# One transformer layer on image patches: output product, second normalisation and up product moved into the attention before, tokens taken three chunks ahead

## The diff under test

The tokens are taken for chunk c+3 and not c+2, all six pieces behind the up product. The output product of c-1 stands in the second and third step of the attention and not in the last, so that residual, statistics and normalisation of c-1 come in the middle of VectorE's list, and GpSimd's power behind the third mask. The up product uses the banks far[0], far[1], score[1] and value_bank, and not dense. ScalarE does the first normalisation between the two halves of the gelus. The final sum is written over `xn[1]` and stored from there.

```diff
-TURN_AT, TOKENS_AT = 11, 22
+TURN_AT, POWER_AT = 11, 2
-    out_banks, v_banks = [dense[1], far[1]], [score[1], near]
-    turn_banks = [[near, value_bank], [value_bank, score[0]]]
+    out_banks, v_banks = dense, [score[0], near]
+    turn_banks = [[near, value_bank], dense]
-    up_banks = [far[0], far[1], dense[0], dense[1]]
+    up_banks = [far[0], far[1], score[1], value_bank]
...
# sync, body
             if ffn:
+                load_h(c - 1)
                 spread_shares(c - 1)
             if attend:
                 load_guard(c)
-            if prefetch:
-                load_x(c + 3, c + 2)
-            if ffn:
-                load_h(c - 1)
-            if front:
-                store_h(c + 1)
             if late:
                 store(c - 2)
+            if prefetch:
+                load_x(c + 4, c + 3)
+            if norm:
+                store_h(c + 2)
...
# tensor
                 if there(n - 4):
-                    pe.wait_ge(out_ready.sem, out_ready.count(n - 4, 1))
+                    pe.wait_ge(xn_lo_done[1].sem, xn_lo_done[1].all(n - 4))
...
-        def project_out(b, u, attend, front):
-
-            if u == 0 and there(b - 1):
-                pe.wait_ge(out_ready.sem, out_ready.all(b - 1))
-            if u == 1 and attend:
-                pe.wait_ge(exp_far.sem, exp_far.count(b + 1, 14))
+        def project_out(b, u):
+
+            if there(b - 1):
+                pe.wait_ge(out_ready.sem, out_ready.count(b - 1, u + 1))
+            else:
+                pe.wait_ge(h_ready.sem, h_ready.count(b + 3, u + 1))
...
# tensor, body
-            if tok:
-                tokens(m, 0)
-                tokens(m, 1)
...
                     scores_t(c, i)
-                    if tok and i == 2:
-                        tokens(m, 2)
                     scores_t_near(c, i, front)
-                    if ffn and i == G - 1:
-                        project_out(b, 0, attend, front)
-                        project_out(b, 1, attend, front)
+                    if ffn and i in (1, 2):
+                        project_out(b, i - 1)
...
+            if ffn:
+                turn_ffn(b)
+            if front:
+                project_v(n, 0, 0)
+                project_v(n, 0, 1)
+            if ffn:
+                for k in range(KH):
+                    ffn_up(b, k, attend)
             if tok:
-                for piece in range(3, 6):
+                for piece in range(6):
                     tokens(m, piece)
             if front:
-                project_v(n, 0, 0)
-            if ffn:
-                turn_ffn(b, attend)
-            if front:
-                project_v(n, 0, 1)
+                project_v(n, 1, 0)
+                project_v(n, 1, 1)
             if tok:
                 turn_tokens(m)
-            if ffn:
-                for k in range(KH):
-                    ffn_up(b, k, tok)
-            if front:
-                project_v(n, 1, 0)
-                project_v(n, 1, 1)
...
# scalar, body
+            if ffn:
+                split_turned(1, b)
+            if front:
+                keep_v(n, 0)
+            if ffn:
+                gelus(b, range(G_SLOTS))
+            if norm:
+                normalise_front(c + 2)
+            if ffn:
+                gelus(b, range(G_SLOTS, KH))
             if tok:
                 keep_turned_h(m, 0)
                 keep_turned_h(m, 1)
...
# vector, body
-            if front:
-                rotate(n, 0)
-                split_qk(n, 0)
-                middle_part(n, 0)
-                last_part(n, 0)
-                rotate(n, 1)
-                split_qk(n, 1)
             if ffn:
                 residual(b)
                 stats_of(1, h1, range(TILES))
                 moments_of(1, b)
             if front:
-                middle_part(n, 1)
+                rotate(n, 0)
+                split_qk(n, 0)
             if ffn:
                 normalise(b)
             if front:
+                middle_part(n, 0)
+                last_part(n, 0)
+            if ffn:
+                split_turned(1, b)
+            if norm:
+                dve.wait_ge(h_ready.sem, h_ready.all(c + 2))
+                stats_of(0, h_new, range(TILES))
+                moments_of(0, c + 2)
+            if front:
+                rotate(n, 1)
+                split_qk(n, 1)
+            if norm:
+                shift_front(c + 2)
+            if front:
+                middle_part(n, 1)
                 last_part(n, 1)
             if ffn:
-                split_turned(1, b)
-            if tok:
-                dve.wait_ge(h_ready.sem, h_ready.all(m))
-                stats_of(0, h_new, range(TILES))
-                moments_of(0, m)
-            if ffn:
-                split_g(b, 0)
-            if tok:
-                shift_front(m)
-            if ffn:
-                for pair in range(2, KH, 2):
+                for pair in range(0, KH, 2):
                     split_g(b, pair)
...
# gpsimd, body
             if tok:
-                split_x(m, 0)
-                split_x(m, 1)
+                split_x(c + 3, 0)
+                split_x(c + 3, 1)
             if attend:
                 for i in range(G):
                     mask(c, i)
-            if ffn:
-                power(1, b)
-            if tok:
-                power(0, m)
+                    if ffn and i == POWER_AT:
+                        power(1, c - 1)
+            elif ffn:
+                power(1, c - 1)
+            if norm:
+                power(0, c + 2)
...
# ahead of the loop, tensor
+        for piece in range(6):
+            tokens(2, piece)
+        turn_tokens(2)
```

More of the change, by code:

```diff
@@ L482, in store, with body @@
             sp.wait_ge(out_ready.sem, value)
-            sp.dma_start(dst.rearrange("t p d -> p t d"), h1[:, :, :]).then_inc(out_stored.sem, 16)
-        def body(c, attend=True, front=True, tok=True, prefetch=True, ffn=True, late=True):
+            sp.dma_start(dst.rearrange("t p d -> p t d"), xn[1][:, :, :]).then_inc(out_stored.sem, 16)
+        def body(c, attend=True, front=True, norm=True, tok=True, prefetch=True, ffn=True, late=True):
             if ffn:
+                load_h(c - 1)
                 spread_shares(c - 1)
@@ L503, in _ @@
         load_x(1, 0)
+        store_h(0)
         load_x(2, 1)
         load_stack(0, -1)
-        store_h(0)
+        store_h(1)
+        load_x(3, 2)
         body(0, ffn=False, late=False)
@@ L509, in _ @@
         body(2)
-        with sp.Fori(3, CHUNKS - 3) as c:
+        with sp.Fori(3, CHUNKS - 4) as c:
             body(c)
[L512 to L516, removed]
+        body(CHUNKS - 4, prefetch=False)
+        body(CHUNKS - 3, prefetch=False, tok=False)
+        body(CHUNKS - 2, prefetch=False, tok=False, norm=False)
+        body(CHUNKS - 1, prefetch=False, tok=False, norm=False, front=False)
+        body(CHUNKS, prefetch=False, tok=False, norm=False, front=False, attend=False)
+        body(CHUNKS + 1, prefetch=False, tok=False, norm=False, front=False, attend=False, ffn=False)
         sp.wait_ge(out_stored.sem, out_stored.all(CHUNKS - 1))
@@ L529, in tokens @@
                 if there(n - 4):
-                    pe.wait_ge(out_ready.sem, out_ready.count(n - 4, 1))
+                    pe.wait_ge(xn_lo_done[1].sem, xn_lo_done[1].all(n - 4))
                 elif there(n - 1):
[L532 to L538, removed]
+                    pe.wait_ge(h_ready.sem, h_ready.all(n - 1))
             steps = [(k, a, b) for k in range(KF) for a, b in ((x_hi, w["tok_hi"]), (x_lo, w["tok_hi"]), (x_hi, w["tok_lo"]))]
@@ L555, in turn_tokens, with turn_ffn @@
                     mm.then_inc(tok_done.sem, 1)
-        def turn_ffn(b, attend):
+        def turn_ffn(b):
             pe.wait_ge(xn_done[1].sem, xn_done[1].all(b))
-            if attend:
-                pe.wait_ge(o_ready.sem, o_ready.all(b + 1))
             for k in range(KD):
+                pe.wait_ge(h1_ready.sem, h1_ready.count(b, k + 1))
                 for t in range(TILES):
@@ L570, in turn_front @@
             pe.wait_ge(xn_done[0].sem, xn_done[0].all(n))
+            if there(n - 1):
+                pe.wait_ge(v_ready.sem, v_ready.all(n - 1))
+            if there(n - 3):
+                pe.wait_ge(gelu_done.sem, gelu_done.all(n - 3))
             for k in range(KD):
@@ L597, in project_v @@
                 if image == 0:
-                    pe.wait_ge(exp_far.sem, exp_far.all(n - 1))
+                    pe.wait_ge(o_ready.sem, o_ready.all(n - 1))
                 else:
@@ L618, in scores @@
                     pe.wait_ge(exp_far.sem, exp_far.all(c - 1))
-            if f == 1:
                 pe.wait_ge(v_ready.sem, v_ready.count(c, 2))
-            if f == 2 and there(c - 2):
-                pe.wait_ge(gelu_done.sem, gelu_done.count(c - 2, 6))
+            if f == 1 and there(c - 2):
+                pe.wait_ge(gelu_done.sem, gelu_done.count(c - 2, 7))
             if f >= 4:
@@ L727, in project_out, with ffn_up @@
```

(128 more changed lines are left out.)

3 lines of the change are left out of this document (removed).

## The computation

```python
def _layernorm(x, axis=-1, eps=1e-05): ...
def attn(x):                                   # 16 heads of 16, latent 64, rotary on half, causal
    q_lat, k_lat, v_lat = (x @ Wq_down), (x @ Wk_down), (x @ Wv_down)   # each (b, t, 16, 64)
    q_c, q_e = q_lat @ Wq_up_c, q_lat @ Wq_up_e
    k_c, k_e = k_lat @ Wk_up_c, k_lat @ Wk_up_e
    v = v_lat @ Wv_up
    q = concat([q_c, rope(q_e)]); k = concat([k_c, rope(k_e)])
    att = softmax(where(causal, q @ k.T / sqrt(16), -inf))
    return (att @ v).reshape(b, t, 256) @ Wc
def ffn(x):                                    # weights are sign(w) times the row's mean of |w|
    return gelu(x @ bw1.T + b1) @ bw2.T + b2   # 256 -> 1024 -> 256
h = patches(x) @ W                             # x (64, 3, 224, 224), patch 16: (64, 196, 768) @ (768, 256)
h = h + attn(_layernorm(h))
h = h + ffn(_layernorm(h))                     # (64, 196, 256), fp32
```

## Baseline

| | before |
|---|---|
| measured, median of 3 | 1790.8 us (1787.74 to 1791.18) |
| the profiled execution, its own time | 1796.01 us |
| its span in the trace | 1794.3 us |
| PE (TensorE) busy | 1625.1 us, 91% |
| DVE (VectorE) busy | 1473.4 us, 82% |
| ACT (ScalarE) busy | 1016.9 us, 57% |
| POOL (GpSimd) busy | 599.6 us, 33% |
| mean granted TensorE clock | 0.973 |

### One profiled run, no edit

How to read it: one execution, slowest core, us unless ns; L and a number is a source line. 1 busy time by engine, 2 the same in 40 slices (tenths; PEclk the granted TensorE clock), 3 DMA queues, 4 the chain that set the end, 5 groups by cost and what they waited for, 6 DMA issues and landing times.

```text
span 1794.3 us, 48133 instructions
## 1 busy us (share of the span) xinstructions
PE 1625.1 (91%) x15648; PEld 1471.3 (82%) x15648; DVE 1473.4 (82%) x3174; ACT 1016.9 (57%) x2109; POOL 599.6 (33%) x647
## 2 busy tenths in 40 slices
PE   6667999999999999999999999999999999999874
PEld 6656888888888888888888888888888888888764
DVE  4556888889988888899888888998888889988843
ACT  0243666556656665566566655665666556656441
POOL 1132343334323433343234333432343334322220
PEclk9878999999999999999999999999999999999887
DMA  5234345444444454444444545444345444443411
GB/s 204 95 100 133 106 145 152 146 144 126 125 139 112 139 149 145 143 129 123 140 111 138 150 146 148 126 121 141 103 144 150 146 143 126 126 118 104 118 34 36
DMA packets 130894, 229.79 MB, mean 128 GB/s; under 512 B 34878, under 2 KB 113312, under 8 KB 119840
## 3 DMA queue, kind: packets, MB, share of 16 engines
q1 hardware_dynamic: 130848, 229.18, 43.1%
HBM read 149.22 MB, written 65.03 MB: 119 GB/s over the span
## 4 chain that ended last, share of the span: by engine, by line
PE 49%; issue 15%; DVE 13%; DMA 9%; ACT 5%; POOL 3%; SPq 2%; DVEq 1%; ACTq 0%; POOLq 0%
PE dense L542 11%; PE dense L756 6%; DMA g<-shares 5%; PE value_bank L706 3%; DVE g_hi L1193 3%; DVE g_lo L1196 3%; PE score L638 2%; PE dense L725 2%; PE score L605 2%; PE far L725 2%; PE far L638 2%; PE score L634 2%; SPq L419 2%; PE far L670 2%; DMA shares<-sums 2%
## 5 line engine op out<-in xcount | busy, mean ns | idle before, releaser
L1315 POOL TENSOR_SCALAR_AFFINE_SELECT e_far<-e_far 128x512 f32<-128x512 f32 x256 | 169.0, 660 | 524.1 <-ACT e_far L936 524.0
L936 ACT ACTIVATE e_far<-far 128x392 f32<-128x392 f32 x352 | 166.3, 501 | 123.1 <-PE far L670 123.0
L1307 POOL TENSOR_TENSOR x_lo<-x_raw,x_hi 128x1176 fp32r<-128x1176 f32 x62 | 165.8, 2695 | 203.1 <-ACT x_hi L871 203.1
L1112 DVE TENSOR_REDUCE negmax<-score 98x2 f32<-98x392 f32 (+1 forms) x384 | 199.0, 551 | 18.6 <-PE score L638 18.6
L1300 POOL TENSOR_TENSOR rstd<-shifted,minus_half 98x4 f32<-98x4 f32 x64 | 75.0, 1172 | 416.6 <-DVE shifted L1064 416.6
L1112 DVE TENSOR_REDUCE negmax<-far 98x2 f32<-98x392 f32 (+1 forms) x384 | 203.2, 556 | 5.7 <-PE far L638 0.4
L1321 POOL TENSOR_SCALAR_AFFINE_SELECT e_near<-e_near 68x272 f32<-68x272 f32 x256 | 201.1, 785 | 0.0
L756 PE MATMUL dense<-g_hi,sign 128*128 128x392 f32 x512 | 195.0, 381 | 0.2
L542 PE MATMUL dense<-x_hi,tok_hi 128*128 128x392 f32 x384 | 141.0, 367 | 42.6 <-DVE h L1202 32.8
L756 PE MATMUL dense<-g_lo,sign 128*128 128x392 f32 x512 | 173.6, 339 | 0.0
L946 ACT ACTIVATE xn<-dense,b,alpha 128x392 f32<-128x392 f32 x64 | 43.4, 678 | 186.4 <-PE dense L756 186.4
(11 more groups left out here) (173 smaller groups left out, 4962.7 us busy)
## 6 DMA issues: line engine op xcount, KB each, us to landing
x_raw<-x_in SPq DMA_DIRECT2D x32, 1176.0 KB, 6.0
parts_kept<-part SPq DMA_DIRECT2D x192, 196.0 KB, 2.9
q_stack<-parts_kept SPq DMA_DIRECT2D x192, 196.0 KB, 3.6
k_stack<-parts_kept SPq DMA_DIRECT2D x192, 196.0 KB, 3.4
h_kept<-h_new SPq DMA_DIRECT2D x32, 392.0 KB
g<-o_sums SPq DMA_DIRECT2D x256, 49.0 KB, 2.2
g<-shares SPq DMA_DIRECT2D x128, 98.0 KB
h_now<-h_kept SPq DMA_DIRECT2D x32, 392.0 KB
```

The lines of the kernel that those rows point to most:

```text
L936: act.activation(e_far[:, i % E_SLOTS, 2 * pair:2 * pair + 2, :].rearrange("k h q -> k (h q)"), far_banks[(2 * i + pair) % 3][:, 0:2 * T], ...
L1112: dve.tensor_reduce(negmax[:, heads, 2 * image + qt], max_banks[f % 4][0:Q, 0:count * keys].rearrange("q (h k) -> q h k", h=count), AX.X, ...
L1307: pool.tensor_tensor(x_lo[:, at, :], x_raw[:, at, :], seen(x_hi[:, at, :]), ALU.subtract).then_inc(x_lo_done.sem, 1)
L1315: pool.affine_select(out=tile, in_=tile, compare_op=ALU.is_ge, fill=0.0, base=0, pattern=[[0, 4], [1, P]], channel_multiplier=-1).then_inc ...
```

## Measured

The kernel now needs 5.1% more time.

The changed kernel takes 1882.26 us, median of 4 runs (1879.78 to 1889.15), against 1790.99 for the kernel before in the same runs: ratio 1.0513, 95% interval 1.0475 to 1.0551. It is 91 us slower, and lies 20 us above the range that was given. The profiled execution has a span of 1887.4 us. Ratios are taken over fast executions; one of the ten executions of the last experiment's kernel took 3856.8 us and is left out of its ratio.

A forecast was written before the change was run, and what follows sets the result against it. GpSimd's masks were taken to pace the attention, 11.6 us for eight steps. The terms summed to +1.5 to 3.5 us a chunk, taken as +1.1 over 29 chunks, +32, less some 4: 1819 us, range 1764 to 1862.

The forecast's parts named there:

- the earlier start of the attention: Ahead of the attention: without the tokens' wait and 2.4 us of tokens, it can start about 3.5 us earlier a chunk.
- the tokens behind it: Behind the attention: all 36 token matmuls stand there, 3.4 us more work a chunk.
- the power: GpSimd's power of the second normalisation, between two masks on the engine that paces the attention: 1.17 us, counted as +1.2.
- its wait: GpSimd waits for residual additions and four statistics behind the output product's second half before the power: 0 to 2 us.
- the up product: Up product, with only one value product left to hide its split behind: +0.4 us a chunk.
- a discount: Some of +1.5 to 3.5 is given back, as VectorE's additions and splits end 2 us behind the scores' start: +1.1 taken.
- the 4 us given for the start: At the run's start the third chunk's tokens fill a wait for the first stacks: some 4 us less.
- The strongest other side: Statistics ready before the third mask ends, row maxima sooner: 1.1 us and part of the maxima's delay won, 1765 us.
- the 1.1 us wait of the tokens for the finishing additions: Token products' wait for the finishing additions, taken away by the change: 32.8 us in the run, about 1.1 a chunk.

The follow-up runs named there:

- the last experiment's kernel: Changed kernel with keys of the chunk before used for the scores and GpSimd's power of the second normalisation left out: 1791.86 us, ratio 0.9996 to the kernel before.

## Looking back

### Why the prediction was wrong

The prediction was slower, and it was; but it said 1819 us, at most 1862, and the kernel took 1882.

**The main cause.** In the changed kernel a chunk takes 54.34 us and not 51.25. VectorE's residual, statistics and normalisation, and GpSimd's power for it, were put into the attention, ahead of the splitting of queries and keys. That made two chains late at once. The masks, which pace the weighing, stand still while GpSimd waits for the statistics and makes the power, and the attention takes 17.08 us and not 14.41. And the key parts reach their stack late, so that the next scores wait for it, 0.75 us a chunk in mean, and 1.8 with the power left out. Around these waits TensorE's clock falls to half, 3.3 us a chunk. With the power left out alone the kernel took 1847.7 us; with the scores freed of this chunk's keys alone 1857.1; with both 1791.9, ratio 0.9996 to the kernel before. With the keys out of the way the power is worth 65 us (1857.1 - 1791.9); with the power away the keys are worth 56 (1847.7 - 1791.9). The power among the masks is the larger of the two, and neither explains the result by itself.

**The terms one by one.** The prediction summed, at the start of the next scores, -3.5 us for the earlier start of the attention, +3.4 for the tokens behind it, +1.2 for the power, 0 to 2 for its wait and +0.4 for the up product: +1.5 to +3.5 us a chunk. From that it took a discount, about 1.4 from the middle, since VectorE's additions and splits end 2 us behind the start of the scores in the kernel before, and went on with +1.1. Against the measured means of 22 chunks, us a chunk (what the half clock costs is the mean of a stretch less its mean in chunks at full clock, 19.68 - 19.31 and 17.08 - 16.13):

| term | forecast | measured |
|---|---|---|
| earlier start, from the first query product to the attention | -3.5 | -3.54 |
| work behind the attention: tokens, and the up product's wait | +3.4 and +0.4 | +3.41 |
| power and its wait: attention in chunks at full clock, 16.13 for 14.41 | +1.2 to +3.2 | +1.72 |
| discount: from the scores to the first query product at full clock, 13.58 for 14.15 | about -1.4 | -0.57 |
| TensorE at half clock, in the scores and in the attention | none | +0.37 and +0.95 |
| wait for the key stack | none | +0.75 |
| all | +1.1 | +3.09 |

**The step that failed** is the sum itself, which put two terms at nothing without a reason. It had none for the key stack, whose chain of stores and loads was just in time before, and none for TensorE's clock, which fell around the new waits: together +2.07 us a chunk. The terms it did name come to +1.02 with the discount, so +1.1 was near, but by luck: the discount was sized wrong, with 0.57 us at full clock where 1.4 had been taken (0.20 in the mean over all chunks, with the half clock in it), the up product waited 0.04 us and not 0.4, and GpSimd's wait was 2.42 us in every chunk, above the 0 to 2 that were estimated, though the attention at full clock grew by only 1.72 with it. That the whole, +3.09, lies inside +1.5 to +3.5 is luck too: it gets there by the two terms that the sum doesn't have.

These two are not to be had singly. In the changed kernel the six chunks with the full clock in their attention still take 54.3 us, since the key stack then comes 1.8 us too late, and eight with the half clock in the attention alone take 53.8 and wait for no key.

Had the sum been taken without the discount, at its middle of 2.5 us and 29 chunks, less the 4 us given for the start, the forecast would have been 1859 us, 23 us from the result in place of 63; with the reasons given it would not have been better founded. VectorE's first row maximum did come earlier, 0.56 us behind the first score and not 1.90. But the stretch from the first score to the first query product is mostly TensorE's own list, with the down product in it: the late maxima had cost 0.57 us of it, not 2. VectorE now stands still ahead of its first maximum (its waits in one chunk; 0.5 us for the scores in one of the kernel before):

```profile
DVE negmax L1108 <- PE score L635: 4.4, 2, 4.0
```

**What was not in the sum** is the key stack. The page before shows 19.6 us of waits for it, but 18.9 of them are two waits ahead of 160 us; in the middle of the run there is none, since the chain ended in time: on average VectorE had the last query part at 30.5 us of the chunk and the last key part at 42.6, and the last key load landed at 50.1, 1.2 us ahead of the next scores. In the changed kernel the query parts stand behind the normalisation and are there at 36.4. The key parts are late by less, 44.2, but SyncE's list has the six query loads (3.7 us) ahead of the key stores: the query loads begin at 37.1 and not at 33.7, and the last key load lands at 53.7, 3.6 us later than before. The chain of waits in one of the nine chunks that wait (start, us, what; the scores start at 1235.64):

```profile
1208.92 1.18 POOL rstd L1296
...
1212.77 3.19 DVE xn L1071 x4
...
1216.47 0.99 DVE part L1166
...
1218.76 3.32 DMA q_stack<-parts_kept
1222.11 4.56 DMA parts_kept<-part
...
1228.70 3.56 DMA parts_kept<-part
1232.29 0.04 issue
1232.33 2.96 DMA k_stack<-parts_kept
```

It leads from the power through VectorE's normalisation and last query part, the query loads, the first key store, the last key store and the last key load to the scores. How much of this lateness is VectorE's order and how much SyncE's list is read from the trace, not measured: no kernel with VectorE's parts first was run.

**The strongest other side** was that the statistics would be there before the third mask ends, that the row maxima would come sooner, and that the 1.1 us wait of the tokens for the finishing additions would be won. The statistics were not there, by 2.42 us in every chunk. The maxima came sooner, worth 0.57 us. The wait was won. The tokens alone pay: the kernel before with all six token pieces behind the attention, and nothing else changed, took 1771.6 us, 21.5 us less. What loses is the rest. Against that kernel the changed one has the same stretches ahead (19.68 and 19.70) and an attention of 17.08 in place of 13.83; even with the power left out and the scores freed of this chunk's keys it stays at 14.71, so putting the output product into the second and third step brought nothing that could be seen. No run moved the output product by itself.

**The placement of the power was no way out.** Behind the fifth mask the wait of 2.42 us is gone, but the kernel took 1872.9 us: the power took 1.71 us there and not 1.17, and the masks behind it still waited for it. Behind the last mask it took 1901.9: the masks ran through, the normalisation came late, and with it the turn (1.9 us a chunk) and the query parts (37.0 us and not 36.4), and the last key load landed at 54.3. My expectations for the two, 1815 to 1850 and 1820 to 1860, left out the key stack and the clock.

### What to carry to other kernels

Before work is moved forward into a stage, list every in-order list that it enters, and what stands behind it there: here it was moved ahead of splits, stores and loads that the next scores need, and that chain had no idle time in the middle of the profile, as it was merely not yet late. Read how many us it has to spare (here 1.2), and move nothing longer ahead of it. Do not take a discount from a sum for slack that you have not priced: read how long the stretch would be if only the other engine set it. Look at chunks one by one before you trust a mean: here the slow attention and the wait for the keys fell on different chunks, and that alone says that two limits lie close together. When one limit is removed and a third of the expected gain appears, look at which wait grew, and remove both in one kernel before you judge either.

### What the runs showed of the hardware

**The clock.** No single wait of TensorE in the middle of the changed kernel was longer than 2.2 us, and still its granted clock fell to half (1.2 GHz) for 3.4 us, in 16 of 22 chunks in the attention, where the waits for the masks are, and in 5 in the scores behind a wait for the key stack. The length of one wait doesn't decide it: the kernel before had one of 2.6 us for the tokens and kept its full clock. It follows the waits, not the amount of work: 3.3 us a chunk at half clock in the changed kernel, 1.7 with the power left out, 0.2 with the power left out and the scores freed of this chunk's keys, none in the middle of the kernel before. So a wait can cost more than its own length: 8 weighing matmuls took 0.88 us for 0.54, the same stretch of scores and query products 20.9 us for 19.3, and the run had TensorE busy 42.5 us longer with the same matmuls.

**VectorE beside GpSimd.** In the changed kernel VectorE's long instructions stand beside the masks. The same subtraction and normalisation, within the attention and, for the subtraction, again behind it where no mask is made (order of time, changed kernel):

```profile
941.24 2.82 DVE L1156 TENSOR_TENSOR qk<-qk,part 128x784 f32<-128x784 f32 x1
943.98 2.50 DVE L1071 TENSOR_SCALAR xn<-h,moments,rstd 98x256 f32<-98x256 f32 x4
...
954.13 0.98 DVE L1156 TENSOR_TENSOR qk<-qk,part 128x784 f32<-128x784 f32 x1
```

It took 2.82 us beside the masks and 0.98 away from them; the normalisation 2.50 here (2.78 in mean) and 1.38 in the kernel before, where it stood behind the masks. Single masks are slower too, 1.36 and 1.29 us for far masks at 943.20 and 946.16 that take 0.63 otherwise, but all masks together got cheaper: a far and a near one take 1.330 us in mean on the page and not 1.445. The price is not a fixed one: the subtraction took 1.60 us beside the masks of the kernel before, and 1.02 in mean in the kernel without the power. So the normalisation, once among the masks, made the parts behind it later than durations read in the kernel before would say; this is read from the traces, and no run took the two engines apart. The Trainium skill, SBUF — State Buffer, section "Who interferes with whom", states that a VectorE instruction with two SBUF inputs contends with a GpSimd instruction that reads SBUF. This case's trace agrees for the subtraction, with 2.82 against 0.98 us.
